# Decoder layer on eight cores: the first batch's last residual, norm, turn, router and expert halves moved by one or two steps of the attention loop

**Profile.** The page is one execution under the profiler, slowest core; times in us unless marked ns, Lnnn a source line. Parts: engine busy times, 40 slices in busy tenths (PEclk is TensorE's granted clock), DMA queues, the critical chain, the costliest instruction groups (busy, mean ns, idle before and its releaser), DMA issues.

```text
span 239.1 us, 6592 instructions; the slowest of 8 cores (234.6 to 239.1 us)
## 1 busy us (share of the span) xinstructions
PE 221.2 (93%) x2633; PEld 168.2 (70%) x2633; DVE 176.2 (74%) x325; ACT 153.6 (64%) x375; POOL 137.0 (57%) x127
## 2 busy tenths in 40 slices
PE   7569969999999998999999998999978899999994
PEld 3358436675547665666666665899768899999993
DVE  2749974359985578487987877899394989899444
ACT  2748975999666345779999898988514496333000
POOL 5071692630415404567887767659799744504993
PEclk9999997999999999999999999999999999999999
DMA  6999867006296499295595960001598054550001
GB/s 148 212 319 324 284 216 299 3 0 214 88 259 110 99 132 237 46 225 93 178 189 146 307 254 3 3 3 27 93 366 354 11 175 149 211 178 3 0 3 69
DMA packets 12066, 36.03 MB, mean 151 GB/s; under 512 B 4054, under 2 KB 8022, under 8 KB 9090
## 3 DMA queue, kind: packets, MB, share of 16 engines
q1 hardware_dynamic: 12036, 35.62, 52.3%
HBM read 30.14 MB, written 0.42 MB: 128 GB/s over the span
## 4 chain that ended last, share of the span: by engine, by line
PE 44%; DVE 22%; POOL 11%; DMA 7%; issue 7%; ACT 6%; SPq 1%; POOLq 1%; DVEq 0%; ACTq 0%
PE psum L1362 30%; DVE ew_lo L945 7%; POOL acc L654 6%; DMA raw<-qkv_w 5%; DVE negm L1198 3%; POOL P_lo L640 3%; PE psum L1571 3%; DMA raw<-expert_w 2%; PE psum L1629 2%; DVE wqkv_lo L945 2%; PE psum L1409 2%; ACT P L894 2%; PE psum L1597 1%; DVE kbd L1009 1%; POOL att L634 1%
## 5 line engine op out<-in xcount | busy, mean ns | idle before, releaser
L1362 PE MATMUL psum<-nT_hi,ew_hi 128*128 128x100 f16 (+1 forms) x384 | 67.0, 221 | 1.9 <-DVE ew_lo L945 1.4
L640 POOL TENSOR_TENSOR P_lo<-P,P_hi 128x400 f16<-128x400 f32 (+1 forms) x48 | 50.9, 1071 | 30.0 <-ACT P L894 29.8
L1362 PE MATMUL psum<-nT_hi,ew_lo 128*128 128x100 f16 (+1 forms) x384 | 67.1, 221 | 0.0
L1362 PE MATMUL psum<-nT_lo,ew_hi 128*128 128x100 f16 (+1 forms) x384 | 67.1, 221 | 0.0
L945 DVE SCALAR_TENSOR_TENSOR ew_lo<-raw,ew_hi 128x512 f16<-128x512 f32 x64 | 50.1, 829 | 0.0
L687 ACT ACTIVATE ew_hi<-raw 128x512 f16<-128x512 f32 x64 | 37.0, 631 | 11.1 <-DMA raw<-expert_w 10.0
L1362 PEld LDWEIGHTS psum<-nT_hi,ew_hi 128*128 128x128 f16 x384 | 37.5, 98 | 1.6 <-issue 1.5
L1362 PEld LDWEIGHTS psum<-nT_lo,ew_hi 128*128 128x128 f16 x384 | 37.5, 98 | 0.7 <-issue 0.6
L1362 PEld LDWEIGHTS psum<-nT_hi,ew_lo 128*128 128x128 f16 x384 | 37.5, 98 | 0.0
L654 POOL TENSOR_TENSOR acc<-acc,tmp 128x400 f32<-128x400 f32 (+1 forms) x15 | 24.4, 1625 | 20.5 <-DVE tmp L1075 18.8
L1198 DVE TENSOR_REDUCE negm<-psum 100x1 f16<-100x722 f32 x32 | 29.1, 908 | 7.5 <-PE psum L1571 7.0
(11 more groups left out here) (166 smaller groups left out, 507.1 us busy)
## 6 DMA issues: line engine op xcount, KB each, us to landing
raw<-expert_w SPq DMA_DIRECT2D x16, 1024.0 KB, 6.7
raw<-xqkv_w SPq DMA_DIRECT2D x3, 1024.0 KB, 6.8
raw<-ctx SPq DMA_DIRECT2D x4, 722.0 KB, 9.1
KS<-k_hi SPq DMA_DIRECT2D x16, 180.5 KB, 4.7
raw<-qkv_w SPq DMA_DIRECT2D x2, 1024.0 KB, 12.9
KS<-k_lo SPq DMA_DIRECT2D x8, 180.5 KB, 5.7
raw<-qkv_w SPq DMA_DIRECT2D x2, 512.0 KB, 6.9
raw<-out_w SPq DMA_DIRECT2D x1, 1024.0 KB, 7.2
```

Source lines behind the costliest of these rows:

```text
L640: pool.tensor_tensor(P_lo[r][0:m, 0:HB * T], P32[n % len(P32)][0:m, :], P_hi[r][0:m, 0:HB * T], ALU.subtract).then_inc(p_los, 1)
L1362: mm = pe.matmul(dst, a, b, start=(n == 0), stop=(n == 3 * KD - 1), skip_group_check=parts > 1)
```

**Old kernel.**

| what | value |
|---|---|
| time, median of 3 runs | 259.01 us (240.3 to 265.82) |
| the profiled execution's own time | 241.25 us |
| its span on the slowest core | 239.1 us (all cores 234.6 to 239.1) |
| busy share of the span: PE, DVE, ACT, POOL | 93%, 74%, 64%, 57% |
| chain that ended last | PE 44%, DVE 22%, POOL 11%, DMA 7%, issue 7%, ACT 6% |

**Task.**

```python
def reference(x, ctx, ...):
    x = x + self_attention(layernorm(x))              # 16 heads, distance decay
    x = x + cross_attention(layernorm(x), ctx)        # 722 keys per batch, then W_proj
    x = x + ffn(layernorm(x))
    return x

def ffn(tokens, router_w, router_b, expert_w):        # 16 experts, 512 x 512 each
    probs = softmax(tokens @ router_w.T + router_b)
    top_p, top_i = top_k(probs, 6)
    gate = zeros(T, 16); gate[top_i] += top_p / sum(top_p)
    out = sum(tokens @ expert_w[e] * gate[:, e:e + 1] for e in range(16))
    return out / sum(gate) + EPS * sum(top_p)
```

**Patch.** The first batch's chain moves forward: the statistics of its residual are taken in step (5, 1) and no longer behind X's evacuation; its normalisation follows in the same step as the shift; T 0 goes from (5, 4) to (5, 3) and is evacuated in its own step; R 0 goes from (6, 0) to (5, 4). The halves E 0 to E 3 then fill (5, 5) to (7, 0) in one row, two parts each; E 3 leaves (7, 3) and (7, 4), and E 4 and E 5 start one quarter earlier. One of four groups of five dummy products goes, the one beside R. Splits of the weights of experts 4 and 5 move by a few steps. GpSimd waits for the second batch's shift before its first half. The gates are spread behind four halves of the second batch (three before), and the fill "tail6" (unit I 1, now in a bank of its own) comes one half later.

```diff
-STD_AT, NORM_AT, TURN_AT, ROUTE_AT = (5, 2), (5, 3), (5, 4), (6, 0)
+STD_AT, TURN_AT, ROUTE_AT = (5, 1), (5, 3), (5, 4)
-IDLE_AT = {(5, 1): ("T", 0), (5, 2): ("T", 0), (5, 3): ("T", 0), (5, 5): ("R", 0)}
+IDLE_AT = {(5, 1): ("T", 0), (5, 2): ("T", 0), (5, 3): ("R", 0)}
-    (TURN_AT, 1, [("T", 0)]), (ROUTE_AT, 1, [("R", 0)]), ((6, 1), 2, [("E", 0), ("E", 1), ("E", 2)]),
-    ((7, 1), 1, [("G", 0), ("I", 0)]), ((7, 3), 2, [("E", 3)]),
+    (TURN_AT, 1, [("T", 0)]), (ROUTE_AT, 1, [("R", 0)]),
+    (after(ROUTE_AT, 1), 2, [("E", 0), ("E", 1), ("E", 2), ("E", 3)]), ((7, 1), 1, [("G", 0), ("I", 0)]),
-FILL_AT[7, 5] = [(("E", 4), 0, KD)]
-FILL_AT["end0"] = [(("E", 4), 1, KD)]
-FILL_AT["end1"] = [(("E", 4), 2, KD), (("E", 4), 3, KD)]
-FILL_AT["end2"] = [(("E", 5), _part, KD) for _part in range(KD - 1)]
+FILL_AT[7, 4] = [(("E", 4), 0, KD)]
+FILL_AT[7, 5] = [(("E", 4), 1, KD)]
+FILL_AT["end0"] = [(("E", 4), 2, KD)]
+FILL_AT["end1"] = [(("E", 4), 3, KD), (("E", 5), 0, KD)]
+FILL_AT["end2"] = [(("E", 5), _part, KD) for _part in range(1, KD - 1)]
-OWN_BANK = {("G", 0): 2, ("I", 0): 3, ("E", 5): 4, ("T", 1): 5}
+OWN_BANK = {("G", 0): 2, ("I", 0): 3, ("E", 5): 4, ("T", 1): 5, ("I", 1): 6}
-    _hi = {4: (2, 3, 4, 5), 5: (1, 4, 5, 5), ...
-    _lo = {4: ((4, 4), (4, 5), (5, 4), (5, 4)), 5: ((5, 4), (6, 4), (6, 5), (6, 5)), ...
+    _hi = {4: ((4, 2), (4, 3), (4, 4), (4, 5)), 5: ((5, 0), (5, 4), (5, 5), (6, 0)), ...
+    _lo = {4: ((4, 4), (4, 5), (5, 0), (5, 2)), 5: ((5, 4), (6, 4), (6, 4), (6, 5)), ...
-HALF_BANKS = (2, 3, 4, 7, 6, 5, 2, 3)
+HALF_BANKS = (2, 3, 4, 1 - LAST_RING, 7, 5, 2, 3)
+GATES_BEHIND = 4
@@ gpsimd
+            pool.wait_ge(ln3.shift, LB)
             pool.wait_ge(gate_ld[0], 16)
             filled(pool, ("I", 0))
             for e in range(NH):
@@ scalar
                 if (u, c) == STD_AT:
                     inverse_std(ln3, 0)
-                if (u, c) == NORM_AT:
                     normalised(ln3, 0)
@@ vector
                 if kind == "X":
                     filled(dve, unit)
-                    statistics(ln3, unit[1])
@@
+                if (u, c) == STD_AT:
+                    evacuate((u, c))
                 if c < HB and u + 1 < NU:
                     maximum((u + 1) * HB + c)
...
-                evacuate((u, c))
+                if (u, c) == STD_AT:
+                    statistics(ln3, 0)
+                else:
+                    evacuate((u, c))
...
             evacuate("tail2")
+            statistics(ln3, 1)
@@ tensor
-                if e == 3:
+                if e == GATES_BEHIND:
                     spread_gates()
+                elif e == GATES_BEHIND + 1:
+                    pe.wait_ge(gate_ev, 2)
                     fill("tail6")
```

More of the change, by code:

```diff
@@ L130 @@
         if _part == _parts - 1 and _point not in EARLY:
-            _at = POINTS[POINTS.index(_point) + 1] if _point in POINTS else _point
+            _at = POINTS[POINTS.index(_point) + 1] if _point in POINTS and _unit != ("T", 0) else _point
             EVACUATE_AT.setdefault(_at, []).append(_unit)
@@ L136 @@
 LATER = [u for u in FILL if u[0] != "E"]
-OWN_BANK = {("G", 0): 2, ("I", 0): 3, ("E", 5): 4, ("T", 1): 5}
+OWN_BANK = {("G", 0): 2, ("I", 0): 3, ("E", 5): 4, ("T", 1): 5, ("I", 1): 6}
 RING = [u for u in FILL if u not in OWN_BANK]
+LAST_RING = RING.index(("R", 1)) % 2
 SPLIT_AT, SPLIT_LO_AT = {}, {}
@@ L143 @@
 for _unit, _piece in ((e, PIECE["expert", e]) for e in range(1, NH)):
-    _hi = {4: (2, 3, 4, 5), 5: (1, 4, 5, 5), 7: ("end0", "end0", "end1", "end1")}.get(_unit, (1, 2, 3, 5))
-    _lo = {4: ((4, 4), (4, 5), (5, 4), (5, 4)), 5: ((5, 4), (6, 4), (6, 5), (6, 5)), 6: ((7, 0), (7, 4), "end0", "end1"),
+    _hi = {4: ((4, 2), (4, 3), (4, 4), (4, 5)), 5: ((5, 0), (5, 4), (5, 5), (6, 0)),
+           7: ("end0", "end0", "end1", "end1")}.get(_unit, ((_unit, 1), (_unit, 2), (_unit, 3), (_unit, 5)))
+    _lo = {4: ((4, 4), (4, 5), (5, 0), (5, 2)), 5: ((5, 4), (6, 4), (6, 4), (6, 5)), 6: ((7, 0), (7, 4), "end0", "end1"),
            7: ("tail1", "tail1", "tail1", "norm")}.get(_unit, ((_unit, 2), (_unit, 4), (_unit, 4), (_unit + 1, 1)))
     for _c, _point, _chunk in zip(_hi, _lo, chunks_of(_piece)):
-        SPLIT_AT.setdefault(_c if _unit == 7 else (_unit, _c), []).append(_chunk)
+        SPLIT_AT.setdefault(_c, []).append(_chunk)
         SPLIT_LO_AT.setdefault(_point, []).append(_chunk)
-HALF_BANKS = (2, 3, 4, 7, 6, 5, 2, 3)
+HALF_BANKS = (2, 3, 4, 1 - LAST_RING, 7, 5, 2, 3)
+GATES_BEHIND = 4
 FULL = list(range(NH, E))
@@ L155 @@
 LAST_BANKS = (2, 2, 3, 0)
-GATE_GROUPS = ((7, 0, range(0, 5)), (6, 0, range(5, 10)), (5, 0, range(10, 15)), (RING.index(("R", 1)) % 2, 0, range(15, E)))
+GATE_GROUPS = ((7, 0, range(0, 5)), (6, 0, range(5, 10)), (5, 0, range(10, 15)), (LAST_RING, 0, range(15, E)))
 def decoder_layer(nc, x_in, ctx_in, qkv_w, out_w, xqkv_w, xproj_w, router_w, expert_w, qk_bias, row_bias, decay,
@@ L1670, in _ @@
                 bk = HALF_BANKS[e]
-                if e == 3:
+                if e == GATES_BEHIND:
                     spread_gates()
+                elif e == GATES_BEHIND + 1:
+                    pe.wait_ge(gate_ev, 2)
                     fill("tail6")
                 for k, (gate_bank, _, _) in enumerate(GATE_GROUPS):
-                    if e >= 3 and gate_bank == bk:
+                    if e >= GATES_BEHIND and gate_bank == bk:
                         pe.wait_ge(gate_ev, k + 1)
+                if bk == 1 - LAST_RING:
+                    pe.wait_ge(plain_ev, NH)
                 if bk in HALF_BANKS[:e]:
@@ L1691, in _ @@
                     pe.wait_ge(gate_ev, len(GATE_GROUPS))
+                    pe.wait_ge(half_mul, HALF_BANKS.index(1 - LAST_RING) + 1)
                 else:
```

**After the run.** Run time went up by 1.9%.

The changed kernel is slower: 245.0 us median of four executions (244.16 to 265.83), beside 249.66 us of four of the kernel before (239.74 to 265.82). Executions in which a die runs at a lower clock raise both medians, so the ratio compares the others: 1.0189, with a 95% interval of 1.0143 to 1.0234. The profiled execution took 245.26 us (241.25 before), with spans of 239.0 to 243.2 us on the eight cores (234.6 to 239.1).

What follows compares the result with a forecast made beforehand. It took VectorE's second-batch chain behind the loop, stretched by GpSimd, to hold TensorE. 2.4 us idle plus 0.5 us, less 1 us, gave about 2 us: 239.0 us from 241.25, range 236.0 to 259.0 us.

Steps and rivals of the forecast that it cites:

- VectorE's chain gets 2.5 us shorter without GpSimd beside it: Behind the loop, second batch: three splits fall from 3.56 to about 1.9 us, the shift from 0.98 to some 0.2 us.
- The shorter chain fills TensorE's idle time: TensorE can use only its own idle time: 1.4 us between 175 and 180 us, about 1 us up to 190 us.
- GpSimd's delay is hidden in its idle 4.12 us: Sixteen held operations of 17.2 us end near 194 us; most delay hidden, VectorE's shared splits from 190 us lose about 1 us.
- The halves moved out of group 7 are worth a net 0.5 us: Half E 3, 48 products or 2.0 us, leaves (7, 3) and (7, 4) for earlier loop steps: net gain 0.5 us.
- The fourth half covers the rest of the router's chain: In the tail, a fourth half ahead of the gates fills what remains of the router's chain; no separate size given.
- The way to the other side: Held halves push GpSimd's additions and VectorE's splits of experts 8 to 15 later, binding the tail: 243 us, no separate chance.
- the band within 2%: Whole kernel's time within 2% of before: chance 0.76, beside 0.16 for faster and 0.08 for slower by over 2%.
- The rival: The way to the other side: GpSimd's additions and VectorE's splits bind the tail, 243 us beside 241.25; no separate chance.

**Why the prediction was wrong.**

The prediction said 239.0 us, 0.9% less than the profiled 241.25; measured was a ratio of 1.0189, 245.0 us. The main cause is that the change delays VectorE's first multiplications of the second batch's halves by 3.9 us (66.5 to 70.4 us behind the start of group 4, which is ScalarE's copy of that group's maxima, as medians of the eight cores; the second one from 67.0 to 71.2), and everything behind them is one row of VectorE's splits and multiplications with no slack in it: from the second multiplication to that of expert 8 it took 23.5 to 23.7 us in all eight kernels (medians of eight cores), and the end followed 19.3 us behind expert 8 on core 0 before and after. Each of three parts of the change causes such a delay when it is added alone to the kernel before: GpSimd's hold one of 2.6 us at expert 8 (93.3 for 90.7 us, ratio 1.0167 with 1.0096 to 1.0237), the longer loop one of 2.5 us (93.2 us, 1.0111 with 1.0058 to 1.0164), the gates behind four halves one of 2.3 us (93.0 us, 1.0081 with 1.0045 to 1.0117). Together they cost 4.0 us and not 7.4, because they are late paths to the same multiplications: hold and loop came to 94.7 us, order and loop to 94.5, all three to 94.7. In the changed kernel GpSimd is the one that comes last: on seven of the eight cores the second multiplication starts 0.1 us behind the end of the first batch's halves. Hold and order without the loop were not run together. That is also why undoing one part tells so little: without the hold the changed kernel still took 1.0161 of the time before, and with the old order of the gates still 244.80 and 243.52 us.

Point by point:

- **VectorE's chain gets 2.5 us shorter without GpSimd beside it: right.** With the hold alone in the kernel before, the shift ended 2.4 us earlier, and three splits fell from 3.56 to 1.89 us. In the whole change 0.9 us of it is left (52.5 to 51.6), since the loop ends 1.4 us later. The Trainium skill agrees (SBUF — State Buffer, section "Who interferes with whom"): a VectorE instruction with two inputs in SBUF and a GpSimd instruction that reads SBUF contend, and one blocks the other fully.
- **The shorter chain fills TensorE's idle time: wrong, the step that failed first.** The prediction summed TensorE's idle time up to 190 us and took it as the gain. With the hold alone the gain did reach VectorE's copy of I 1 (the second batch's turned residual, to which its products are added), which came 1.5 us earlier (66.0 to 64.5), and was lost right behind it: the first multiplication waited for GpSimd and came 1.2 us later (66.5 to 67.7). Between the first multiplication and that of expert 8, TensorE was busy for all 24.2 us on core 0 before the change, and VectorE too, except for 0.83 and 0.82 us of waiting for GpSimd; it never waited for TensorE there. In the changed kernel TensorE waits 2.4 us for multiplications that it did not wait for before.
- **GpSimd's delay is hidden in its idle 4.12 us: wrong in size.** With the hold alone GpSimd ended the first batch's halves 6.6 us later (63.0 to 69.6); 6.6 less 4.1 is 2.5, and the multiplication of expert 8 came 2.6 us later. The prediction counted 17.2 us for GpSimd's sixteen operations; from the first start to the last end they took 18.3 us before the change (171.81 to 190.11 on core 4) and 19.4 us when held. It had the rows for this but left out that multiplications take the additions in order, with two buffers, so that VectorE waits as soon as GpSimd has no slack (2.65 and 1.53 us before the first two multiplications on core 0 with the hold alone). It also left out that the held halves now lie beside VectorE's four splits of expert 8: one addition took 3.50 us instead of 1.03, the 2.48 us of those splits longer. It had booked the contention on VectorE, and there it did not fall: the four splits took 2.48 us as before.
- **The halves moved out of group 7 are worth a net 0.5 us: wrong sign.** The loop ends 1.4 us later. In group 5 the norm's statistics, which wait behind the maxima and the residual on VectorE, are now asked for one step earlier and with the normalisation in the same step, so ScalarE stands for 1.51 and 0.23 us between the exponentials of steps (5, 1) and (5, 2); step (5, 1) grew from 1.56 to 3.90 us and group 5 from 9.8 to 10.8 us. With the halves dealt out as before, group 5 was still 10.8 us long, so the halves are not its cause; the few splits that moved with the chain were not told apart from it. Group 6 grew by 0.9 us (10.6 to 11.5); from group 5's middle to group 6's end TensorE waited 2.0 us for VectorE's maxima on core 0, 0.5 us before, and these share the steps with the router; no run separates the router's move from the halves'. Group 7 lost only 0.5 us although it lost 36 products, which by an estimate from the 1.06 us of 24 such products (core 0 before, from 176.77 us) take 1.6 us.
- **The fourth half covers the rest of the router's chain: wrong.** The gates were split at 62.3 us and the first spread gate was copied at 66.4; before it was 63.1 and 63.8. The half was put ahead of a result that was already there. The turn of I 1, whose copy VectorE has in its program ahead of all multiplications, came behind five halves instead of three, and the order of gates and I 1 alone delayed that copy by 2.4 us (66.0 to 68.4).
- **The way to the other side** was named, held halves that push GpSimd's additions and VectorE's later work, with 243 us, 1.75 us more than before; its direction is what happened, and its size was too small: the hold alone took 1.0167 of the time before, about 4.0 us, of which 2.6 us are the delay at expert 8; behind it the granted clock fell to 0.50 on five of eight cores, and VectorE ended 20.1 to 21.3 us behind it there, for 19.3 to 19.7 us on the other three. The measured 1.9% lies in the band within 2% that had a chance of 0.76, but as a loss. The rival deserved more weight than a forecast of a gain beside it: the forecast stood on a busy share, the rival on an order of dependences.

The loop part alone moved the multiplication of expert 8 by 2.5 us, more than its 1.4 us of loop. On five of eight cores GpSimd began its halves late, because the first batch's gates landed later: their 6 KB store, on whose landing the transfer that spreads them waits, met a 16 KB load of instructions. On all 32 cores of the four kernels with the moved halves that load started 0.78 to 1.49 us behind the store's issue, the store's last two packets started 0.01 to 0.04 us behind its end, and the spreading transfer was issued 2.85 to 3.79 us behind the store; on all 32 cores of the other four kernels no such load ran in that time, and it was issued 1.35 to 1.40 us behind the store. What stays open is which engine's program was loaded and why the moved halves bring its load to that moment, what the router's move and the halves each cost in group 6, and what hold and order cost together without the loop.

**What to carry to other kernels.**

An idle gap of an engine is no budget for a delay until one knows who consumes its next result and when; take the delay (here 6.6 us), subtract the gap (4.1 us), and follow the rest through the consumer's program order. Holding an engine back so that it does not disturb one stage moves its work onto the next one, so look at what runs there. And when late paths meet at one instruction, undoing one of them shows next to nothing (1.0161 for 1.0189 here); add each part alone to the kernel before.

**What the runs showed of the hardware.**

- A GpSimd addition that began just ahead of four VectorE splits in a row (187.01 to 189.49 us, core 0 of the changed kernel) lasted from 186.88 to 190.38 us, its own 1.03 us and all of the splits' 2.48 us. Where GpSimd's operations followed each other beside three such splits, both grew: the splits took 3.56 us instead of 1.89, and of GpSimd's operations of 1.03 us four took 1.36 to 1.48 us (core 0 of the kernel before, 168.62 to 175.29 us).
- One stretch with TensorE busy for 0.83 of 2.00 us (loop moved, halves dealt out as before, core 0) was followed by a granted clock of 0.50, and 24 products of 100 columns that took 1.06 us at a clock of 1.00 took 2.00 us. On the other die the clock stayed 1.00 in the same steps, and group 6 was 1.1 us longer there, so in that kernel the lower clock did not set the group's length.
- A store of 6 KB from SBUF landed 1.34 to 1.39 us behind its issue on 32 cores; where a 16 KB load of instructions started 0.78 to 1.49 us behind the issue, on 32 others, it landed after 2.83 to 3.78 us, and its last two packets started only when the load was over.
